# Local heads' values taken from the common value projection, stored, and loaded back as overlapping row ranges

## The diff under test

The own values are projected for all 16 heads (four matmuls of 512 columns instead of two of 512 and two of 256). The part of the four local heads is stored to a new DRAM tensor, with four zeroed rows at each end, and loaded back into `VL` as four overlapping ranges of 72 rows by one DMA. The separate projection of the local values, its two evictions, and the copy in natural order `hT` are gone. As `V_tok` is wider, the transposed keys `K_tok` lie in two places, and own and transposed keys of six head pairs go through four banks (2, 2, 1, 1) instead of three (2, 2, 2). The probabilities times values now wait for the loads at the first pair of heads. Lines without a mark are context, cut.

```diff
@@ -61,8 +61,8 @@
 ...
     order = ["xT"] * sort
-    order += ([f"Vo{k}" for k in range(4)] + [f"Ko{k}" for k in range(3)] + [f"Vs{k}" for k in range(4)] +
-              [f"Kt{k}" for k in range(3)] + ["KL"] + [f"Ks{k}" for k in range(4)] + ["VL0", "VL1"]) * prep
+    order += ([f"Vo{k}" for k in range(4)] + [f"Ko{k}" for k in range(4)] + [f"Vs{k}" for k in range(4)] +
+              [f"Kt{k}" for k in range(4)] + ["KL"] + [f"Ks{k}" for k in range(4)]) * prep
     order += ["RT0", "RT1"] * sort
 ...
@@ -84,6 +84,7 @@
 ...
 V_LOADS = 2 * W
+K_BANKS = ((0, 2), (2, 4), (4, 5), (5, 6))
 ...
@@ -131,7 +132,6 @@
 ...
         xh2 = sb("xh2", [P, TPB, D])
-        hT = sb("hT", [P, NT + 2 * W])
         hTt = sb("hTt", [P, W, NU])
 ...
@@ -146,12 +146,18 @@
 ...
         mixed_kv = sb("mixed_kv", [P, 3, SH * NT])
-        V_tok = mixed_kv[:, 0, 0:2 * SH * DH].rearrange("p (a n) -> p a n", a=2)
-        K_tok = mixed_kv[:, 0, 2 * SH * DH:4 * SH * DH]
+        V_tok = mixed_kv[:, 0, 0:2 * HD].rearrange("p (a n) -> p a n", a=2)
         w_turned = mixed_kv[:, 0, 0:SH * P]
+
+        def k_tok(j0, j1):
+
+            return K_tok[0][:, j0 * NT:j1 * NT] if j1 <= 4 else K_tok[1][:, (j0 - 4) * NT:(j1 - 4) * NT]
+
 ...
         hTn = q_area[:, HP * NT + 2 * NG * P:(HP + 1) * NT + 2 * NG * P]
+        K_tok = (mixed_kv[:, 0, 2 * HD:2 * HD + 4 * NT],
+                 q_area[:, (HP + 1) * NT + 2 * NG * P:(HP + 3) * NT + 2 * NG * P])
         K2 = mixed_kv[:, 1, :].rearrange("p (h n) -> p h n", h=SP_)
 ...
@@ -275,6 +281,7 @@
 ...
         v_d = nc.dram_tensor("values", (2, W, NU, SH * DH), F32, kind="Internal").ap()
+        vl_d = nc.dram_tensor("local_values", (NT + 2 * W, LH * DH), F32, kind="Internal").ap()
         rows_d = nc.dram_tensor("ffn_rows", (S + P, ROW), F32, kind="Internal").ap()
 ...
@@ -295,7 +302,7 @@
 ...
         ln1, ln2 = sem("ln1"), sem("ln2")
-        own_st, srt_st, v2_ld = sem("own_st"), sem("srt_st"), sem("v2_ld")
+        own_st, srt_st, v2_ld, edge_set = sem("own_st"), sem("srt_st"), sem("v2_ld"), sem("edge_set")
         mixing_turn, values_turn = sem("mixing_turn"), sem("values_turn")
 ...
@@ -330,7 +337,6 @@
 ...
-        hT_in = hT[:, W:W + NT]
 ...
@@ -384,15 +390,21 @@
 ...
             sp.dma_start(rows_d[S:S + P, :], zero_row).then_inc(row_st, 16)
+            for at in (0, NT + W):
+                sp.dma_start(vl_d[at:at + W, 0:P], zero_row[0:W, 0:P]).then_inc(edge_set, 16)
+                sp.dma_start(vl_d[at:at + W, P:2 * P], zero_row[0:W, 0:P]).then_inc(edge_set, 16)
 ...
                 if not (isinstance(b, int) and b < 0):
-                    sp.wait_ge(v2_ld, 16 * V_LOADS * (b + 1))
+                    sp.wait_ge(v2_ld, 16 * (V_LOADS + 1) * (b + 1))
                     sp.sem_inc(values_turn, 1)
                 sp.wait_ge(act_evac, a_base(b) + au["Vo3"] + 1)
-                sp.dma_start(v_d[0].rearrange("(a s) u c -> (s u) a c", s=2), V_tok).then_inc(own_st, 16)
+                sp.dma_start(v_d[0].rearrange("(a s) u c -> (s u) a c", s=2), V_tok[:, :, LH * DH:HD]).then_inc(own_st, 16)
+                for s in range(2):
+                    sp.dma_start(vl_d[W:W + NT, :].rearrange("(u a s) c -> s u a c", a=2, s=2)[s],
+                                 V_tok[s * NU:(s + 1) * NU, :, 0:LH * DH]).then_inc(own_st, 16)
                 sp.wait_ge(act_evac, a_base(b) + au["Vs3"] + 1)
 ...
@@ -400,7 +412,7 @@
 ...
                                          ).then_inc(srt_st, 16)
-                sp.wait_ge(own_st, 16 * (b + 2))
+                sp.wait_ge(own_st, 16 * 3 * (b + 2))
                 sp.sem_inc(values_turn, 1)
 ...
@@ -409,6 +421,10 @@
 ...
                     sp.wait_ge(pv_full, PAIRS * (b + 1))
+                if isinstance(b, int) and b < 0:
+                    sp.wait_ge(edge_set, 64)
+                windows = [bass.AP(vl_d.tensor, 0, [[LH * DH, WIN], [GQ * LH * DH, NG], [1, LH * DH]])]
+                sp.dma_start(VL[:, :, :], windows[0]).then_inc(v2_ld, 16)
                 for k in range(2):
 ...
@@ -595,7 +611,6 @@
 ...
-            v.memset(hT[:, :], 0.0)
             v.memset(zero_row, 0.0)
 ...
@@ -1192,7 +1207,6 @@
 ...
                 act.wait_ge(act_evac, turned)
-                a.copy(hT_in.rearrange("p (u t) -> p u t", t=W), hTt[:].rearrange("p t u -> p u t"))
                 a.copy(hTn, hTt[:].rearrange("p t u -> p (t u)"))
 ...
@@ -1214,8 +1228,7 @@
 ...
                     u, bk = use(f"Vo{k}")
-                    at, width = V_PARTS[k % 2]
-                    evac(u, bk, V_tok[:, k // 2, at:at + width], bk[:, 0:width])
+                    evac(u, bk, V_tok[:, k // 2, k % 2 * 512:(k % 2 + 1) * 512], bk[:, :])
 ...
@@ -1223,20 +1236,15 @@
 ...
-            def local_values(use):
-                for i in range(2):
-                    u, bk = use(f"VL{i}")
-                    evac(u, bk, VL[:, 2 * i:2 * i + 2, :], bk[0:WIN, :].rearrange("p (g d) -> p g d", g=2))
-
             def own_keys(use):
-                for i in range(3):
+                for i, (j0, j1) in enumerate(K_BANKS):
                     u, bk = use(f"Ko{i}")
-                    evac(u, bk, K2[:, 2 * i:2 * i + 2, 0:NT], bk[:, :].rearrange("p (j n) -> p j n", j=2))
+                    evac(u, bk, K2[:, j0:j1, 0:NT], bk[:, 0:(j1 - j0) * NT].rearrange("p (j n) -> p j n", n=NT))
             def turned_keys(use):
-                for i in range(3):
+                for i, (j0, j1) in enumerate(K_BANKS):
                     u, bk = use(f"Kt{i}")
-                    evac(u, bk, K_tok[:, i * 512:(i + 1) * 512], bk[:, :])
+                    evac(u, bk, k_tok(j0, j1), bk[:, 0:(j1 - j0) * NT])
 ...
@@ -1309,7 +1317,7 @@
 ...
                     if not (isinstance(b, int) and b < 0):
-                        act.wait_ge(own_st, 16 * (b + 1))
+                        act.wait_ge(own_st, 16 * 3 * (b + 1))
                         act.wait_ge(srt_st, 16 * V_LOADS * (b + 1))
 ...
@@ -1340,10 +1348,9 @@
 ...
                     second_norm(b - 1)
-                if prep:
-                    local_values(use)
                 if sort:
-                    in_order(m, a_base(b) + au["VL1"] + 1)
+                    act.wait_ge(vec_full, v_base(b) + v_uses(att, prep, sort)[f"Q{HP // 2 - 1}"] + 1)
+                    in_order(m, a_base(b) + au["Ks3"] + 1)
                     r_turned(use)
 ...
@@ -1527,9 +1534,8 @@
 ...
                 o = open_a(*use(f"Vo{k}"))
-                at, width = V_PARTS[k % 2]
-                col = 2 * HD + LH * DH + at
-                t_.matmul(o[:, 0:width], lhsT=hTn[:, (k // 2) * P:(k // 2 + 1) * P], rhs=w_all[:, col:col + width],
+                col = 2 * HD + k % 2 * 512
+                t_.matmul(o[:, :], lhsT=hTn[:, (k // 2) * P:(k // 2 + 1) * P], rhs=w_all[:, col:col + 512],
                           start=True, stop=True).then_inc(act_full, 1)
 ...
@@ -1543,38 +1549,31 @@
 ...
                                              .rearrange("p (a d) -> p a d", a=2), lhsT=sorts[rows, h * NU:(h + 1) * NU],
-                                             rhs=V_tok[rows, :, h * DH:(h + 1) * DH], start=True, stop=True)
+                                             rhs=V_tok[rows, :, (LH + h) * DH:(LH + h + 1) * DH], start=True, stop=True)
                 for s2 in range(2):
 ...
-            def local_values(use):
-                for i in range(2):
-                    o = open_a(*use(f"VL{i}"))
-                    for s in range(2):
-                        g = 2 * i + s
-                        last = t_.matmul(o[0:WIN, s * LH * DH:(s + 1) * LH * DH], lhsT=hT[:, GQ * g:GQ * g + WIN],
-                                         rhs=w_all[:, 2 * HD:2 * HD + LH * DH], start=True, stop=True)
-                    last.then_inc(act_full, 1)
-
 ...
                 o = open_a(*use(f"Ko{i}"))
-                for k in range(2):
-                    last = project(o[:, k * NT:(k + 1) * NT], HD + (LH + 2 * (2 * i + k)) * DH)
+                j0, j1 = K_BANKS[i]
+                for j in range(j0, j1):
+                    last = project(o[:, (j - j0) * NT:(j - j0 + 1) * NT], HD + (LH + 2 * j) * DH)
                 last.then_inc(act_full, 1)
 ...
                 o = open_a(*use(f"Kt{i}"))
-                for k in range(4):
-                    last = t_.transpose(o[:, k * P:(k + 1) * P], K2[:, 2 * i + k // 2, (k % 2) * P:(k % 2 + 1) * P], ident[:, :])
+                j0, j1 = K_BANKS[i]
+                for k in range(2 * (j1 - j0)):
+                    last = t_.transpose(o[:, k * P:(k + 1) * P], K2[:, j0 + k // 2, (k % 2) * P:(k % 2 + 1) * P], ident[:, :])
                 last.then_inc(act_full, 1)
 ...
                 j0, j1 = K_PARTS[half]
-                pe.wait_ge(act_evac, use(f"Kt{(j1 - 1) // 2}")[0] + 1)
+                pe.wait_ge(act_evac, use(f"Kt{1 if half == 0 else 3}")[0] + 1)
                 o = [open_a(*use(f"Ks{2 * half + s2}")) for s2 in range(2)]
 ...
@@ -1582,9 +1581,9 @@
 ...
```

(10 more changed lines are left out.)

## The computation

```python
h = layernorm(x) * (1 + ca) + sa
q = merge_heads(x @ w_q); k, v = split(x @ w_kv)          # x is h here; merge_heads: (b, 16, t, 64)
lv, sv = v[:, :4], v[:, 4:]                               # local values, sorted values
blv = look_around(bucketed(lv, 64), -1.0)                 # buckets i-1, i, i+1; masked outside the sequence
local_out = einsum('bnij,bnje->bnie', softmax(where(edge, neg, dots)), blv)
bv_r = einsum('buv,bvtd->butd', R, bv)                    # R: softmax over buckets, bv: bucketed(sv)
sink_out = einsum('buij,buje->buie', attn2, concat([bv_r, bv], axis=2))
x = x + ga * (concat([local_out, sink_out]) @ w_out + b_out)
x = x + gb * moe(layernorm(x) * (1 + cb) + sb)            # 8 experts and a shared one, top 2S (expert, token) pairs
```

## The kernel as it stood

| | |
|---|---|
| time, median of 3 runs (us) | 979.59 (978.13 to 980.37) |
| profiled execution: time, span (us) | 979.03, 977.3 |
| TensorE matmul busy (us, share of the span) | 822.0, 84% |
| TensorE weight load busy | 709.7, 73% |
| VectorE busy | 656.4, 67% |
| ScalarE busy | 506.6, 52% |
| GpSimd busy | 323.6, 33% |
| mean granted TensorE clock | 0.946 |
| 60 to 640 us: matmul busy of 580.00 us, granted clock, share of the DMA engines | 537.19, 0.98, 0.50 |
| chain that ended last: TensorE, VectorE, issue, DMA, ScalarE | 63%, 11%, 9%, 6%, 4% |

### One profiled run, no edit

The page is one execution under the profiler, slowest core; times in us unless marked ns, Lnnn a source line. Parts: engine busy times, 40 slices in busy tenths (PEclk is TensorE's granted clock), DMA queues, the critical chain, the costliest instruction groups (busy, mean ns, idle before and its releaser), DMA issues.

```text
span 977.3 us, 31568 instructions
## 1 busy us (share of the span) xinstructions
PE 822.0 (84%) x10959; PEld 709.7 (73%) x10960; DVE 656.4 (67%) x2000; ACT 506.6 (52%) x1259; POOL 323.6 (33%) x282
## 2 busy tenths in 40 slices
PE   5789899999999999999999995799677887778750
PEld 4557778878878878877877874589577777677740
DVE  4874866876876786786696685576556666555526
ACT  3555656655655755755665652355344544434530
POOL 1411211211320320320320320100277777767772
PEclk9999999999999999999999998799788999888995
DMA  9865265275365365356446457400022222222338
GB/s 271 270 119 78 68 123 77 72 128 73 80 119 89 68 111 102 65 101 102 74 92 104 77 119 141 128 12 1 18 37 40 38 40 39 39 37 39 42 37 257
DMA packets 118833, 86.16 MB, mean 88 GB/s; under 512 B 62388, under 2 KB 102384, under 8 KB 118656
## 3 DMA queue, kind: packets, MB, share of 16 engines
q1 hardware_dynamic: 104096, 74.24, 36.8%
q0 software_dynamic: 12800, 9.83, 7.5%
q10 hardware_dynamic: 1888, 1.44, 0.6%
HBM read 46.86 MB, written 38.62 MB: 87 GB/s over the span
## 4 chain that ended last, share of the span: by engine, by line
PE 63%; DVE 11%; issue 9%; DMA 6%; ACT 4%; DVEq 4%; POOL 1%; ACTq 0%; POOLq 0%; SPq 0%
PE bank L1502 11%; PE bank L1659 6%; PE bank L1650 5%; PE bank L1609 5%; PE bank L1532 5%; PE bank L1632 4%; DMA ffn_sum<-Pe,scatter_at 4%; PE bank L1587 3%; PE bank L1544 3%; PE bank L1555 3%; DVEq L1033 3%; PE bank L1941 3%; PE bank L1571 2%; PE bank L1952 2%; PE bank L1630 2%
## 5 line engine op out<-in xcount | busy, mean ns | idle before, releaser
L523 POOL TENSOR_TENSOR Pe<-smask,Sc 128x512 f32<-128x512 f32 x92 | 107.1, 1197 | 340.5 <-DVE Sc L730 340.5
L1180 ACT COPY mixed_kv<-bank 128x512 f32<-128x512 f32 (+1 forms) x224 | 111.2, 526 | 105.1 <-PE bank L1502 47.8
L569 POOL DMA_INDIRECT ffn_sum<-Pe,scatter_at x72 | 119.4, 1658 | 40.9 <-DVE gather_at L1042 21.6
L1502 PE MATMUL bank<-split 128*128 128x256 f32 x768 | 119.7, 295 | 0.0
L1405 ACT ACTIVATE mixed_kv<-bank,biasT 128x128 f32<-128x128 f32 x288 | 82.2, 368 | 53.5 <-PE bank L1941 53.5
L1502 PEld LDWEIGHTS bank<-split 128*128 128x128 f32 x768 | 98.0, 189 | 7.4 <-issue 5.2
L559 POOL DMA_INDIRECT Pe<-ffn_rows,gather_at x72 | 71.2, 989 | 83.8 <-DVE gather_at L1042 62.2
L1941 PE MATMUL bank<-mixed_kv 128*128 128x128 f32 x576 | 86.9, 300 | 0.5 <-DVE mixed_kv L1037 0.5
L1952 PE MATMUL bank<-q_area,mixed_kv 128*128 x576 | 84.6, 294 | 0.5 <-ACT mixed_kv L1405 0.5
L699 DVE TENSOR_TENSOR Mt<-bank,smask 128x512 f32<-128x512 f32 x96 | 62.0, 686 | 27.6 <-PE bank L1609 25.8
L1941 PEld LDWEIGHTS bank<-mixed_kv 128*128 128x128 f32 x576 | 79.5, 214 | 1.0 <-ACT mixed_kv L1399 0.6
(11 more groups left out here) (257 smaller groups left out, 1681.9 us busy)
## 6 DMA issues: line engine op xcount, KB each, us to landing
mixed_kv<-values SPq DMA_DIRECT2D x128, 192.0 KB, 7.2
values<-mixed_kv SPq DMA_DIRECT2D x16, 768.0 KB, 3.4
values<-RT SPq DMA_DIRECT2D x64, 96.0 KB
values<-feats SPq DMA_DIRECT2D x64, 96.0 KB
ffn_sum<-Pe SPq DMA_DIRECT2D x2, 2112.0 KB, 17.9
gates<-gate_rows SPq DMA_DIRECT2D x1, 2048.0 KB, 9.9
ffn_rows<-h_row SPq DMA_DIRECT2D x16, 128.0 KB, 6.1
w<-in_L_ffn_W_dram SPq DMA_DIRECT2D x1, 2048.0 KB, 8.4
```

Source lines behind the costliest of these rows:

```text
L523: nc.gpsimd.tensor_tensor(*spread_of(j), ALU.mult).then_inc(p_ready, 1)
L569: nc.gpsimd.indirect_dma_start(sums_d[k % 2], bass.IndirectOffsetOnAxis(ap=scatter_at[:, k:k + 1], axis=0), y[k], None, compute_op=ALU.add ...
L1180: a.copy(out, in_).then_inc(act_evac, 1)
L1502: last = t_.matmul(out, lhsT=w_[:, col:col + P], rhs=h_, start=(k == 0), stop=(k == len(parts) - 1))
```

## On the chip

Run time went down by 1.1%.

The changed kernel takes 966.05 us (median of 4 runs, 963.35 to 973.11) beside 979.98 us before (4 runs, 978.13 to 984.09): a ratio of 0.9888, 95% interval 0.9851 to 0.9926, or about 11 us less; the two medians alone lie 13.9 us apart. The profiled execution took 964.21 us, its span is 962.5 us, and the mean granted clock is 0.947 (0.946 before); from 60 to 400 us it is 1.00 in both profiles.

The account below looks back on a forecast made before the run. TensorE's chain of matmuls was taken to bound the attention slots: 1.73 us removed against about 1.0 us added, net -0.73, plus 0.1 of waits, about -0.6 us a slot, about -10 us over 16 slots: 969.5 us, range 965 to 977.

Parts of the forecast that it names:

- TensorE sets the pace, and 1.73 us a slot leave its path: Attention slots: the chain of waits is almost wholly TensorE's matmuls; removing the local values' projection takes 1.73 us off each slot.
- ScalarE's 0.57 us: Chain of waits from 400 to 440 us before the change: the only ScalarE wait of note, 0.57 us long.
- What ScalarE loses gives nothing by itself: ScalarE: two evictions and a copy go, two widen from 378 to 585 ns; off the path, so this alone gives nothing.
- 512 more columns cost 1.0 us a slot: Own values on TensorE: two of four matmuls widen from 256 to 512 columns, about 1.0 us at 1.49 us per 768 columns.
- About 0.1 us of new waits from splitting the keys: Second sorted-value bank, waiting for the third key bank's eviction, and sorted keys: 0.1 us a slot together.
- The rival: Shorter ring distance: TensorE waits for full evictions at two to three places a slot, 1.2 to 1.7 us; near 990 us; slower 0.07.
- The round trip of the local values through DRAM costs nothing: Loads of the local values: one more load in a gap of 29 us, and waiting one pair earlier, costs nothing.
- The sum: Whole kernel: -0.73 + 0.1, about -0.6 us a slot, over 16 slots about -10 us, giving 969.5 us.

## Review

### Why the prediction was right

The main cause is that TensorE's order of work is the path in the attention slots, and that a loop slot of 35.88 us (one turn of the hardware loop, one sequence's attention) lost 0.80 us of it: 1.73 us for the local values' separate projection, less 0.84 us for the wider own values and a net 0.13 us for new waits. That sums to -0.76 us; another 0.07 us went at the scores behind the second pair of own values, and rounding of the rows leaves the rest. The forecast was 969.5 us, in a range of 965 to 977; the kernel took 966.05 us, 0.9888 of before (0.9851 to 0.9926).

- **TensorE sets the pace, and 1.73 us a slot leave its path.** Right. With the whole local step left out of the kernel before, its matmuls and its evictions, the slot fell from 35.88 to 34.15 us and the kernel to 953.86 us, 0.9771 of before (0.9724 to 0.9818). One reading behind it was too strong: ScalarE's 0.57 us is not the only piece of note on the chain. Evictions of the probabilities and of the heads take 0.59, 0.59 and 0.50 us more in the same slot (from 437.36, 443.01 and 443.61 us). They are as long after the change, so the sum did not suffer.
- **What ScalarE loses gives nothing by itself.** Right, but only half of the story. With the copy in natural order left out and the local values' evictions cut to 16 columns, the slot stayed at 35.88 us and the kernel at 0.9987 of before (0.9958 to 1.0016). With the local values' matmuls left out and the evictions kept, however, the slot fell by only 0.67 us. TensorE's results go through three PSUM banks in turn, which ScalarE empties, and the next user of the local values' bank then waited for an eviction that stands behind the second norm on ScalarE. The prediction did not see that the 1.73 us come free only because the change takes the evictions away too.
- **512 more columns cost 1.0 us a slot.** This is the term that was mis-sized: it measured 0.84 us, two pairs at 1.91 instead of 1.49 us. The forecast divided a pair's time by its 768 columns. But 256 columns more added 0.42 us, so by the two widths about 0.23 us of a pair do not grow with its columns (an estimate: 1.49 less three times 0.42), and the average spreads them over the columns added. The local values' own row gave the better price: its four matmuls of 256 columns (eight records in the trace) took 1.73 us, and two more such matmuls make 0.87 us. With the old width put back in the changed kernel, the slot fell by 0.79 us, to 34.30 us. The Trainium skill says in "FP8 and Floating Point Precision", section "TensorE Precision Notes", that true FP32 makes four passes through the array, and in "TensorE: Matmul & The Clock Gate", section "Step-by-step: what each phase is for", that one column enters in each cycle; at the 2.4 GHz level, which the granted clock of 1.00 shows for this stretch, 256 columns more would by these pages be an estimated 256 x 4 / 2.4 GHz = 0.43 us. The trace agrees: 0.42 us for each of the two widened matmuls.
- **About 0.1 us of new waits from splitting the keys.** Right: +0.25 us ahead of the mixed values, where TensorE waits for the eviction of the third key bank (0.38 us), and about -0.13 us at the mixed keys. With three key banks again, and two empty uses passed on early to keep the ring's count, the changed kernel's slot fell from 35.09 to 34.96 us. The rival, a wait for a full eviction at two or three places that ends near 990 us, did not come: the chain has this one new wait.
- **The round trip of the local values through DRAM costs nothing.** Right as far as the runs show: the loads start 28 us before the values are needed, and no matmul between 200 and 520 us waits for a DMA, though the queue moved 83.16 MB instead of 74.24. No run tested it by itself, but two kernels bound it. The changed kernel with the old width, which has the round trip and the split keys, has a slot of 34.30 us; the kernel before without the local step, which has neither, one of 34.15 us. The split keys are worth 0.13 us of the difference, so about 0.02 us is left for the round trip and whatever else differs. "DMA: Bandwidth & Descriptors" in the Trainium skill, section "Rules for kernel authors", advises to issue a transfer early and to wait on its semaphore late; this trace agrees, with the 28 us.
- **The sum.** The forecast had -0.6 us for each of 16 slots. A steady loop slot lost 0.80 us, 8.8 us over the eleven of them. The larger part of the gap of 0.2 us a slot is the overpriced widening (0.16 us). What the kernel gained beyond these 8.8 us lies in the first and last slots and behind them, whose lengths differ by a few microseconds between profiles, and was not separated. So it is in part luck that the time came out within 4 us of the forecast: the four runs after the change alone spread from 963.35 to 973.11 us.

The forecast had no term for the 0.07 us at the scores behind the second pair of own values. The code lets this set of scores start only when VectorE has read the two banks of the set before. In the kernel before, VectorE's reading ended at 421.10 us and the scores began at 421.24; with the wider own values it ended at 412.33 us and the scores began at 412.83, so it had 0.50 us to spare. With the old width back in the changed kernel the gap was 0.15 us, and the scores took 1.10 us again. So the narrow own values left a short wait for VectorE, which the wider ones fill. This is read from the timelines and the code; no run tested it by itself.

### What to carry to other kernels

When a projection can be had by widening one that runs anyway, price the columns added by the difference between two widths, not by the average of one. Before taking work off the engine that sets the pace, ask which waits it has been filling: where buffers go round in a ring, the work and its eviction must go together, or the next user of the buffer waits and most of the gain is given back (here 1.06 of 1.73 us). A change in the count of a ring's uses moves every distance in it, so look for the pair of uses that came closer.

### What was not expected of the hardware

An empty use of a ring of buffers is not free. With the keys back on three banks in the changed kernel, two semaphore steps without any work kept the ring's count. Placed on ScalarE behind the second norm, they made six transposes on TensorE take 0.81 instead of 0.66 us and used up the 0.13 us that the same edit saved when they stood earlier (slots of 35.11 and 34.96 us). The steady slot, too, is far sharper than the kernel's time: the eleven steady slots of one profile, about 35 us each, agree within about 0.02 us, while 18 of 19 runs of the kernel before on one chip spread over 13 us (969.35 to 982.73 us; the nineteenth took 985.11), so a term of 0.1 us a slot is to be read from the slot.
